# Turning tokens on VectorE, packing the gate into column groups, and starting expert tiles among the token tiles

## The chip, the cores and the metric

The kernel runs on one core of a Trainium2 chip. The metric is device time in microseconds (us) from launch to end; smaller is better. A core has TensorE (PE in the profile, its weight loads apart as PEld), VectorE (DVE), ScalarE (ACT), GpSimd (POOL) and SyncE (SP); the last three also issue DMA transfers, all of which share 16 DMA engines.

## The reference, cut to what matters

There are 64 samples of 64 channels by 1024 features. Each sample is multiplied by one of 16 small matrices, chosen by its condition. The result is read as 4096 tokens of 1024 features; a gate gives each token 8 logits, and the mean of the outputs of its two best experts is added to the input.

```python
W = L0_cond_weights[itok]                       # one 64x64 matrix per sample
y = einsum('bct,bcd->bdt', x, W)                # 64 x 64 x 1024: 4096 tokens
logits = y @ W_gate + b_gate                    # 8 experts
_, top_idx = top_k(logits, 2)
y_all = relu(einsum('bsd,edh->bseh', y, W_e) + b_e)   # 1024 -> 1024, per expert
out = x + take_along_axis(y_all, top_idx[..., None], axis=2).mean(axis=2)
```

## The kernel before, in words

The work is written out by hand for each engine; semaphores order it. There are two stages.

The **token stage** goes over 32 token tiles of 128 tokens, in 8 groups of 4. For tile n, SP loads 128 rows of x into one of 4 buffers (`rows`), PE multiplies them with a block-diagonal matrix of two samples' weights (`product`, L460, full float32), ACT copies the result to `ys` with its columns reordered (L663) and stores it to the scratch `y_dram`. PE transposes the tile, 8 blocks of 128x128 (L476); ACT and DVE split what comes out into a high and a low part (`high` L627, `low` L793); and for each group PE computes the gate logits from both parts (`gate`, L486 and L488), which ACT copies out (L631) and PE turns back so that tokens lie on partitions (`unstack`, L499). DVE chooses the two best experts of each token (`logits`, `choose`, `masks`), PE counts ranks (`ranks`), DVE turns ranks into addresses (`slots`), and POOL scatters the token numbers into a DRAM table of slots, one list per expert, with 8 indirect DMAs per group (`route`, L344).

The **expert stage** goes over tiles of 128 slots, expert by expert: 69 tiles for these inputs. POOL reads slot numbers and gathers the rows from `y_dram` with 4 indirect DMAs (`gather`, L371); DVE transposes 32x32 blocks (L924); ACT and DVE split into `a_hi` and `a_lo` (L693, L935); PE does 48 matmuls of 128x512 (`products`, L524: high by high, high by low, low by high); DVE adds the bias (L910), ACT applies relu and halves (L687), and POOL adds the rows onto `out`, which must hold x by then, with an accumulating indirect DMA (L397). The weights of an expert come in chunks (`raw`), split into `w_hi` and `w_lo` by ACT (L641) and DVE (L804), half an expert ahead of each tile where there is room.

Between the stages stand `EARLY` = 5 early tiles of expert 0. Their slots are filled before all tokens are routed: `FLOOR` makes expert 0 skip slots where it has fewer tokens than the early tiles need. Their slot numbers are read by small DMAs (L281 on SP, L681 on ACT), POOL fetches the rows with one indirect DMA (`early`, L359), ACT unfolds them (L652) and PE transposes them. x reaches `out` in two ways: SP stores 12 tiles from `rows` during the token stage (L243), two per group, and copies the other 20 from DRAM to DRAM, two tiles at a time, after the last load (`copy`, L267). POOL's first addition onto `out` (`scatter_early`, L385) waits for all of these.

Of the kernel before, what the change touches and what calls it, by code (L numbers as in the profile page):

```python
# [27 lines left out]
def build(nc, x, itok, cond_w, gate_w, gate_b, exp_w, exp_b, out, y_dram, table):  # L28
# [10 lines left out]
    STORED = 2  # L39
# [3 lines left out]
    EARLY = 5  # L43
    FLOOR = {NG - 5: EARLY - 2, NG - 4: EARLY - 1, NG - 3: EARLY}
# [3 lines left out]
    NL = NT + 4  # L48
# [3 lines left out]
    DQ = D // Q  # L52
    WARM = 40
# [8 lines left out]
    slots_at = table.rearrange("(i c) o -> i (c o)", i=R)  # L62
    slots_by = table.rearrange("(i c a) o -> i c (a o)", i=R, a=Q)
    w_rows = exp_w.rearrange("e (k p) h -> (e k p) h", p=P)

    with ExitStack() as ctx:
# [8 lines left out]

        w_hi = sb("w_hi", [P, 4 * HALF], F32R)
        w_lo = sb("w_lo", [P, 4 * HALF], F32R)
# [6 lines left out]
        idx_all = sb("idx_all", [P, COLS, Q], U32)  # L84
# [3 lines left out]
        first = sb("first", [P, EARLY], U32)  # L88
# [3 lines left out]
        part_n = sb("part_n", [P, 1])  # L92
        ident = sb("ident", [P, P])
# [4 lines left out]
        gb = sb("gb", [P, E])  # L98
        stack = sb("stack", [2 * E, E])
        rev = sb("rev", [P, E])  # L100
        rev_i = sb("rev_i", [P, E], I32)
        toks = sb("toks", [P, NTILE], U32)
        top = sb("top", [P, G])
        w12 = sb("w12", [P, 2, G])
        mask = sb("mask", [P, G, E], BF16)
        seen = sb("seen", [P, G + 1, E], BF16)
        rank_f = sb("rank_f", [P, 2, G])
        rank = sb("rank", [P, 2, G], I32)
        rank_tile = sb("rank_tile", [P, 2, G], I32)
        rank_row = sb("rank_row", [P, 2, G], I32)  # L110
        col = sb("col", [P, 2, G])
        short = sb("short", [P, 1])
        short_i = sb("short_i", [P, 1], I32)
        cnt_f = sb("cnt_f", [1, E])
        cnt_i = sb("cnt_i", [1, E], I32)
        ntile_i = sb("ntile_i", [1, E], I32)
        ntile = sb("ntile", [1, E])
        prefix = sb("prefix", [1, 2, 2 * E])
        jump = sb("jump", [1, E])
        warm = sb("warm", [1, 2])  # L120
        turned = ys
# [9 lines left out]
        spare = raw[0:R, 1, :].bitcast(U32)  # L131
# [3 lines left out]
        words = idx_all[:, :, :].rearrange("p c a -> p (c a)").bitcast(F32)  # L135
# [7 lines left out]
        L = word(G * E).rearrange("p (g e) -> p g e", g=G)  # L143
        L2 = word(G * E).rearrange("p (g e) -> p g e", g=G)
        eq = word(G * E).rearrange("p (g e) -> p g e", g=G)
        oh = word(2 * G * E).rearrange("p (r g e) -> p r g e", r=2, g=G)
        picked_at = word(2 * G * E)
        picked = picked_at.rearrange("p (r g e) -> p r g e", r=2, g=G)
        wg = picked_at.rearrange("p (k e) -> p k e", e=E)
        wg2 = a_hi[:, 1, 0:2 * KD * E].rearrange("p (k e) -> p k e", e=2 * E)  # L150
        adr = word(NG * 2 * G).bitcast(U32).rearrange("p (g r s) -> p g r s", g=NG, r=2)
# [3 lines left out]
        LT = words[0:2 * E, used[0]:used[0] + G * P]  # L155
        ge = ge_at.rearrange("p (t e) -> p t e", t=NL)
        assert used[0] - B + max(NL * (E - 1), B + G * P) <= COLS * Q
# [8 lines left out]
        psT = pb("psT", [P, KD, P])  # L166
        psG = pb("psG", [P, BANK])
        psR = pb("psR", [P, BANK])
        ranks_at, sums_at = slice(0, G * E), slice(2 * G * E, 3 * G * E)
        total_at = slice(G * E, G * E + E)  # L170

        def gate_side(w, g, s=None):
            at = w[:, (g % 2) * (G * D) + 2 * HALF:(g % 2 + 1) * (G * D) + 2 * HALF]
            at = at.rearrange("p (k c) -> p k c", k=KD)
            return at if s is None else at[:, :, s * P:(s + 1) * P]
# [8 lines left out]
        s_first = [sem(f"s_first{i}") for i in range(3)]  # L184
        s_yx = [sem(f"s_yx{i}") for i in range(2)]
        s_yg = [sem(f"s_yg{i}") for i in range(2)]
        s_cw, s_gw, s_gb = sem("s_cw"), sem("s_gw"), sem("s_gb")
        s_fill, s_spare, s_const, s_clr, s_dve = sem("s_fill"), sem("s_spare"), sem("s_const"), sem("s_clr"), sem("s_dve")
        s_bd0, s_bd, s_y, s_yc = sem("s_bd0"), sem("s_bd"), sem("s_y"), sem("s_yc")
        s_t, s_thi, s_tc = sem("s_t"), sem("s_thi"), sem("s_tc")  # L190
        s_gw2, s_g, s_LT, s_u = sem("s_gw2"), sem("s_g"), sem("s_LT"), sem("s_u")
        s_mask, s_rank, s_rr, s_adr, s_sched = sem("s_mask"), sem("s_rank"), sem("s_rr"), sem("s_adr"), sem("s_sched")
        s_hi, s_split, s_bias = sem("s_hi"), sem("s_split"), sem("s_bias")
        s_un, s_to = sem("s_un"), sem("s_to")
# [6 lines left out]
        STORES = range(1, NG - 1)  # L201
        left = [(0, 0), (0, 2)] + [(g, 0) for g in STORES] + [(NG - 1, 0), (NG - 1, 2)]
        assert 2 * len(left) + STORED * len(STORES) == NTILE

        SPLITS = {2: 0, 3: 2, 5: 4, 6: 6}
# [7 lines left out]
        def turns(t):  # L213

            n, half, m = t
            return half - (1 if m % 2 else 2)
# [12 lines left out]
        def place(n):  # L229

            return {NTILE - 1: NTILE, NTILE: NTILE - 1}.get(n, n)

        with nc.Block() as block:

            @block.sync
            def _(sp):
# [3 lines left out]
                def store(g, s):  # L240
                    sp.wait_ge(s_xin[s], g * 16 + 16)
                    n = g * G + s
                    sp.dma_start(out[n * P:(n + 1) * P, :], rows[:, s, :]).then_inc(s_xout[s], 16)  # L243

                def turn(g):
                    for s in range(G):
                        if g in STORES and s < STORED:
                            store(g, G - STORED + s)
                        sp.wait_ge(s_y, g * G + s + 1)
                        if g in STORES and s >= G - STORED:  # L250
                            sp.wait_ge(s_xout[s], (g - STORES[0] + 1) * 16)
# [799 lines left out]
```

## Time and profile before

| what | us |
|---|---|
| three runs: median (lowest to highest) | 924.61 (922.62 to 928.01) |
| the profiled execution | 925.29 |
| its span, first to last instruction | 923.6 |
| PE busy in the span | 893.4 |
| DVE, ACT, POOL busy | 408.6, 293.4, 500.4 |

The profiled execution takes 1.7 us more than its span. The mean granted TensorE clock is 0.985 of full speed. Times below count from the start of the span.

### The profile page before, as it was taken

To read this page: it belongs to the slowest core of one execution; us is meant where nothing else is said; L and a number is where in the kernel's file an instruction comes from. 1 tells how busy PE (TensorE), PEld (TensorE's weight loads), DVE (VectorE), ACT (ScalarE), POOL (GpSimd) and SP (SyncE) were. 2 spreads that over 40 slices of the span, in tenths; PEclk is the share of its full clock that TensorE was granted. 3 is DMA by queue.
4 is the path that set the end of the run, shared out by engine and by line. 5 is a ranking of instruction groups with operands and counts; after the bars stand their busy time and mean duration, and the time that the engine had idled before them with its cause. 6 is when DMAs were issued, how large, how long until landed. Compare 5 with 4: busy or idle time off the path is not lost.

```text
span 923.6 us, 16408 instructions
## 1 busy us (share of the span) xinstructions
PE 893.4 (97%) x3988; PEld 703.5 (76%) x3989; DVE 408.6 (44%) x600; ACT 293.4 (32%) x383; POOL 500.4 (54%) x549
## 2 busy tenths in 40 slices
PE   7899989999999999999999999999999999999992
PEld 5555546878888888888888888888888888888882
DVE  4376776346373337333733355335533553333320
ACT  6586852225152224111522142113321421111210
POOL 4036455457667555655565546654675475555420
PEclk9999997999999999999999999999999999999996
DMA  8999989958686449454764467545854745444422
GB/s 317 406 358 361 372 301 310 298 109 235 164 270 144 100 91 289 99 111 95 244 149 99 94 195 191 105 104 121 252 122 91 193 102 113 92 95 100 81 45 45
DMA packets 51391, 163.11 MB, mean 177 GB/s; under 512 B 14178, under 2 KB 14178, under 8 KB 51202
## 3 DMA queue, kind: packets, MB, share of 16 engines
q0 software_dynamic: 26480, 77.78, 39.1%
q1 hardware_dynamic: 18546, 67.65, 20.8%
q10 hardware_dynamic: 6336, 17.34, 4.8%
q8 instruction: 12, 0.20, 0.1%
q14 instruction: 17, 0.14, 0.0%
HBM read 102.28 MB, written 70.94 MB: 188 GB/s over the span
## 4 chain that ended last, share of the span: by engine, by line
PE 87%; DMA 4%; POOL 3%; issue 3%; SPq 0%; ACT 0%; DVE 0%; POOLq 0%; DVEq 0%
PE psO L524 78%; PE psO L460 5%; DMA rows<-in_x 3%; POOL slot_table L344 3%; PE psT L476 2%; PE psG L486 1%; PE psG L488 1%; DMA rows<-y_rows,first 1%; POOL rows L359 0%; PE psR L499 0%; DMA y_rows<-ys 0%; POOL out L397 0%; SPq L271 0%; DVE rows L910 0%; SPq L238 0%
## 5 line engine op out<-in xcount | busy, mean ns | idle before, releaser
L524 PE MATMUL psO<-w_hi,a_hi 128*128 (+1 forms) x1104 | 340.7, 390 | 0.3 <-issue 0.3
L524 PE MATMUL psO<-w_hi,a_lo 128*128 (+1 forms) x1104 | 340.2, 389 | 0.0
L524 PE MATMUL psO<-w_lo,a_hi 128*128 (+1 forms) x1104 | 340.1, 389 | 0.0
L371 POOL DMA_INDIRECT rows<-y_rows,idx_g x256 | 266.8, 1042 | 110.6 <-issue 53.2
L524 PEld LDWEIGHTS psO<-w_hi,a_lo 128*128 128x128 f32 x1104 | 207.3, 188 | 43.1
L524 PEld LDWEIGHTS psO<-w_lo,a_hi 128*128 128x128 f32 x1104 | 207.3, 188 | 42.9
L524 PEld LDWEIGHTS psO<-w_hi,a_hi 128*128 128x128 f32 x1104 | 206.8, 188 | 43.1 <-issue 0.7
L935 DVE TENSOR_TENSOR a_lo<-ys,a_hi 128x1024 fp32r<-128x1024 f32 x64 | 78.4, 1225 | 116.0 <-ACT a_hi L693 116.0
L687 ACT ACTIVATE rows<-rows 128x1024 f32<-128x1024 f32 x35 | 37.1, 1061 | 271.7 <-DVE rows L910 271.7
L687 ACT ACTIVATE ys<-ys 128x1024 f32<-128x1024 f32 x34 | 36.1, 1061 | 266.2 <-DVE ys L910 266.2
L344 POOL DMA_INDIRECT slot_table<-toks,idx_all x64 | 63.2, 988 | 80.5 <-DVEq L847 63.1
L910 DVE TENSOR_TENSOR rows<-psO,bias 128x1024 f32<-128x1024 f32 x35 | 42.9, 1225 | 133.2 <-PE psO L524 113.2
L910 DVE TENSOR_TENSOR ys<-psO,bias 128x1024 f32<-128x1024 f32 x34 | 41.6, 1222 | 134.6 <-PE psO L524 113.7
L397 POOL DMA_INDIRECT out<-rows,idx_s x32 | 60.5, 1889 | 38.5 <-POOL idx_s L393 16.5
L924 DVE STREAM_TRANSPOSE ys<-rows 128x1024 f32<-128x1024 f32 x64 | 79.2, 1237 | 4.5 <-DMA rows<-y_rows,idx_g 4.5
L804 DVE TENSOR_TENSOR w_lo<-raw,w_hi 128x1024 f32 x56 | 65.3, 1221 | 33.7 <-ACT w_hi L641 33.7
L397 POOL DMA_INDIRECT out<-ys,idx_s x32 | 56.1, 1753 | 42.3 <-ACT ys L687 20.1
L367 POOL COPY idx_g<-idx_all 128x4 uint32 x64 | 24.4, 381 | 88.4 <-issue 56.7
L693 ACT CAST a_hi<-ys 128x1024 fp32r<-128x1024 f32 x64 | 66.9, 1045 | 9.7 <-issue 9.5
L460 PE MATMUL psO<-rows,raw 128*128 128x512 f32 x128 | 62.8, 613 | 5.1 <-DMA rows<-in_x 4.0
L793 DVE TENSOR_TENSOR w_lo<-psT,w_hi 128x512 fp32r<-128x512 f32 x64 | 41.4, 686 | 42.9 <-ACT w_hi L627 42.1
L641 ACT CAST w_hi<-raw 128x1024 f32 x56 | 55.3, 1048 | 2.8 <-DMA raw<-in_L_ffn_W_e 2.8
(115 smaller groups left out, 418.6 us busy)
## 6 DMA issues: line engine op xcount, KB each, us to landing
raw<-in_L_ffn_W_e SPq DMA_DIRECT2D x56, 512.0 KB, 6.2
rows<-in_x SPq DMA_DIRECT2D x32, 512.0 KB, 7.8
y_rows<-ys ACTq DMA_DIRECT2D x32, 512.0 KB, 7.3
out<-rows SPq DMA_DIRECT2D x12, 512.0 KB, 6.7
bias<-in_L_ffn_b_e SPq DMA_DIRECT2D x8, 512.0 KB, 8.5
rows<-y_rows,idx_g POOLq DMA_INDIRECT x256
raw<-in_L_ffn_W_e POOLq DMA_DIRECT2D x4, 512.0 KB, 12.4
bias<-in_L_ffn_W_e POOLq DMA_DIRECT2D x4, 512.0 KB, 15.1
```

The lines of the kernel that those rows point to most:

```text
L344: pool.indirect_dma_start(out=table, out_offset=bass.IndirectOffsetOnAxis(ap=adr[:, g, r, s:s + 1], axis=0), in_=toks[:, n:n + 1], in_offs ...
L371: pool.indirect_dma_start(out=rows[:, slot, a * DQ:(a + 1) * DQ], out_offset=None, in_=y_parts, in_offset=bass.IndirectOffsetOnAxis(ap=idx ...
L397: pool.indirect_dma_start(out=out, out_offset=bass.IndirectOffsetOnAxis(ap=idx_s[:, m:m + 1], axis=0), in_=o_sb[m], in_offset=None, comput ...
L460: last = nc.tensor.matmul(psO[s % 2][:, h * BANK:(h + 1) * BANK], bd[:, s, :], rows[:, s, h * BANK:(h + 1) * BANK], start=True, stop=True)
L524: last = nc.tensor.matmul(psO[p][:, h * BANK:(h + 1) * BANK], a[:, p, k * P:(k + 1) * P], w[:, bass.ds(slot + (k * H + h * BANK), BANK)], ...
L641: nc.scalar.copy(w_hi[:, bass.ds(at, H)], raw[:, k, :]).then_inc(s_hi, 1)
L687: nc.scalar.activation(o_sb[m], o_sb[m], ACTF.Relu, scale=0.5).then_inc(s_out, 1)
L693: nc.scalar.copy(a_hi[:, m % 2, :], ys[:, m % 2, :]).then_inc(s_ahi, 1)
L804: V.tensor_tensor(w_lo[:, bass.ds(at, H)], raw[:, k, :], w_hi[:, bass.ds(at, H)], ALU.subtract).then_inc(s_split, 1)
L910: V.tensor_tensor(o_sb[m], psO[m % 2][:, :], bias[:, bass.ds((e % 2) * H, H)], ALU.add).then_inc(s_bo, 1)
L924: V.transpose(ys[:, p, :].rearrange("p (k a i) -> p k a i", k=KD, a=Q), rows[:, p, :].rearrange("p (a k j) -> p k a j", k=KD, a=Q)).then_i ...
L935: V.tensor_tensor(a_lo[:, p, :], ys[:, p, :], a_hi[:, p, :], ALU.subtract).then_inc(s_alo, 1)
```

## The change

- Tokens are no longer transposed by PE. DVE turns each tile in 32x32 blocks straight from `ys` (`turn_tokens`), one instruction of 128x1024, and neither ACT nor DVE splits the tile.
- The gate takes these blocks as they are: its weights are laid out block-diagonally (`wgb`, 32 blocks of 128x32), and 32 float32 matmuls of 128 columns per group go to four column groups of 32 of the array. `unstack` sums the four with one matmul against stacked identities and adds the gate's bias with a second. `logits` disappears, `choose` reads PSUM, and `ranks` takes over the running sums that `masks` made on DVE, with four small matmuls more.
- `EARLY` becomes 7. Early tile t must be full after group t (`less` skips slots where it is not). Its rows are fetched by 4 indirect DMAs of a quarter row, turned by DVE (`turn_early`), split by ACT and DVE. Early tiles 0, 1 and 2 (`MIXED` = 3) are computed among token tiles 20 to 31, two of 8 weight chunks after each token tile's product, into a PSUM buffer of their own (`psE`), their results kept in `o_first`, which lies in the region of `w_lo`.
- On SP the 12 stored tiles are now 20 to 31, each of whose buffers is loaded again only after its own store has landed; the ten copies go out one per token tile from tile 17 on; the small reads for early tile t stand at token tile 4t+12.
- In the table consecutive slots of an expert lie 1 KB apart (4 KB before); the whole table is read back as four 1 KB pieces per row, after the high part of early tile 6.
- DVE's first split of the next expert's weights waits until the first three early results are added onto `out`.

The constants, and the places in the loop over token tiles:

```diff
-    EARLY = 5
-    FLOOR = {NG - 5: EARLY - 2, NG - 4: EARLY - 1, NG - 3: EARLY}
+    EARLY = 7
+    MIXED = 3
...
+        STORES = range(5 * G, NTILE)
+        left = range(0, 5 * G, 2)
+        SPLITS = {2 * k + G + 1: k for k in range(KD)}
+        READS = {G * t + 3 * G: t for t in range(EARLY)}
+        FROM = {G * t + 3 * G + 2: t for t in range(EARLY)}
+        TURNS = {NTILE - 1 - G * MIXED + G * t: t for t in range(MIXED)}
+        TURNS[NTILE - 3] = MIXED
```

On SP, in the loop over token tiles:

```diff
+                for n in range(NTILE):
+                    if n in READS:
+                        read_first(READS[n])
+                    if n in STORES:
+                        store(n)
+                    if n < NTILE - G:
+                        sp.wait_ge(s_y, n + 1)
+                        if n in STORES:
+                            sp.wait_ge(s_xout[n % G], (n - STORES[0]) // G * 16 + 16)
+                        load(n + G)
...
+                    c = n - (STORES[0] - 3)
+                    if 0 <= c < len(left):
+                        copy(c)
```

On POOL, the order of routes and early fetches, and of the first gathers:

```diff
+                for g in range(2, NG):
+                    early(g - 2)
+                    route(g)
+                early(EARLY - 1)
...
                 scatter_early(0)
+                pool.wait_ge(s_idx, 1)
+                gather(tile(0, EARLY))
                 scatter_early(1)
+                gather(tile(0, EARLY + 1))
                 scatter_early(2)
```

On PE, the gate and the order of the work:

```diff
+                def gate(g):
+                    if g:
+                        pe.wait_ge(s_LT, g)
+                    pe.wait_ge(s_turn, g * G + G)
+                    for b in range(NB):
+                        j = b % Q
+                        last = nc.tensor.matmul(psG[j * R:(j + 1) * R, 0:P], wgb[:, b, :], turned[:, g % 2, b, :],
+                                                start=(b < Q), stop=(b >= NB - Q), skip_group_check=True,
+                                                tile_position=(0, j * R))
+                    last.then_inc(s_g, 1)
...
+                for n in range(NTILE):
+                    g = (n - G) // G
+                    product(n)
...
+                    if g >= 0 and n % G == 1:
+                        gate(g)
+                    if g >= 0 and n % G == 2:
+                        unstack(g)
+                    k = n - (NTILE - G * MIXED)
+                    if k >= 0:
+                        early_products(k // G, range(k % G * 2, k % G * 2 + 2))
+                    if g >= 0 and n % G == 3:
+                        ranks(g)
+                early_products(MIXED, hooks={2: lambda: gate(NG - 1), 4: lambda: unstack(NG - 1)})
+                early_products(MIXED + 1, hooks={1: lambda: ranks(NG - 1)})
```

On ACT, what stands before the reading of the table:

```diff
+                early_hi(MIXED + 3)
                 for g in range(NG):
                     act.wait_ge(s_sc[g], LAND)
...
+                    act.dma_start(ys[q * R:(q + 1) * R, 0, :].rearrange("p (a c) -> p a c", a=Q).bitcast(U32),
+                                  slots_by).then_inc(s_tab, 16)
```

On DVE, the turning, the order in the loop, and the wait before the first split of the next expert:

```diff
+                def turn_tokens(n):
+                    s, g = n % G, n // G
+                    dve.wait_ge(s_yc, n + 1)
+                    if g >= 2:
+                        dve.wait_ge(s_g, g - 1)
+                    V.transpose(turned[:, g % 2, :, s * R:(s + 1) * R],
+                                ys[:, s, :].rearrange("p (b i) -> p b i", i=R)).then_inc(s_turn, 1)
...
+                for n in range(NTILE):
+                    g = n // G - 1
+                    k = n - (NTILE - G * MIXED)
...
+                    if g >= 0 and n % G == 2:
+                        choose(g)
+                    turn_tokens(n)
+                    if g >= 0 and n % G == 3:
+                        slots(g)
...
+                    if k > 0 and k % G == 0:
+                        finish_early(k // G - 1)
+                finish_early(MIXED - 1)
...
+                finish_early(EARLY - 1)
+
+                dve.wait_ge(s_add, MIXED * 16)
                 ahead(EARLY)
```

## Rows read from the trace of the kernel before

**Rows 1.** The chain that ended last, in order of time: start, us, what.

```profile
116.25 0.23 PE psG L488
...
117.87 1.72 PE psO L460 x4
119.59 0.89 PE psT L476 x8
...
177.20 8.76 DMA rows<-y_rows,first
...
188.18 272.03 PE psO L524 x1200
460.49 446.38 PE psO L524 x1968
```

**Rows 2.** Two stretches: engine busy times, then granted PE clock, DMA share, GB/s.

```profile
20.00:40.00 20.00, 17.19 (x82) 9.85 (x80) 6.04 (x11) 12.59 (x26) 0.00 (x0) 1.00 1.03 418
140.00:160.00 20.00, 20.00 (x88) 13.24 (x87) 12.65 (x63) 4.36 (x7) 10.87 (x12) 0.80 0.98 312
```

**Rows 3.** PE in order of time at the end of the token stage.

```profile
128.95 1.96 PE L460 MATMUL psO<-rows,raw 128*128 128x512 f32 x4
...
136.28 1.16 PE L476 MATMUL psT<-ident,ys 128*128 128x128 f32 x8 [2.47 <-DVE w_lo L793]
```

**Rows 4.** ACT's and DVE's instructions of 128x1024, by line, first 210 us.

```profile
L663 ACT COPY ys<-psO 128x1024 f32<-128x1024 f32 x32 | 32.4, 1011 | 26.2 <-PE psO L460 26.1
...
L924 DVE STREAM_TRANSPOSE ys<-rows 128x1024 f32<-128x1024 f32 x2 | 2.5, 1245 | 4.5 <-DMA rows<-y_rows,idx_g 4.5
L910 DVE TENSOR_TENSOR rows<-psO,bias 128x1024 f32<-128x1024 f32 x2 | 2.4, 1224 | 4.6 <-PE psO L524 4.4 <-DVE tile_s L898 0.2
```

**Rows 5.** SP's and ACT's DMA issues in order of time: start, us, merged.

```profile
108.47 6.88 SPq L238 DMA_DIRECT2D rows<-in_x  x3
116.64 2.45 SPq L281 DMA_DIRECT2D first<-slot_table  x4
...
130.50 36.46 SPq L267 DMA_DIRECT2D out<-in_x  x10
...
177.73 1.73 ACTq L719 DMA_DIRECT2D idx_all<-slot_table  x4
```

**Rows 6.** DMA issues of the first 210 us: KB each, median us to landing.

```profile
rows<-in_x SPq DMA_DIRECT2D x32, 512.0 KB, 7.8
...
out<-rows SPq DMA_DIRECT2D x12, 512.0 KB, 6.7
...
out<-rows,first_to POOLq DMA_INDIRECT x2, 8.1
```

**Rows 7.** DVE between the stages, in order of time: start, us, [idle before].

```profile
142.18 0.19 DVE L809 TENSOR_TENSOR idx_all<-psR,gb 128x32 f32<-128x32 f32 x1 [0.49 <-PE psR L499]
...
145.30 0.75 DVE L827 TENSOR_TENSOR seen<-seen,mask 128x8 bf16<-128x8 bf16 x4
...
186.40 1.64 DVE L965 COPY idx_row<-idx_all 32x256 uint32<-32x256 uint32 x4 [8.04 <-DMA idx_all<-slot_table]
...
198.51 1.25 DVE L924 STREAM_TRANSPOSE ys<-rows 128x1024 f32<-128x1024 f32 x1 [4.46 <-DMA rows<-y_rows,idx_g]
...
213.78 4.64 DVE L804 TENSOR_TENSOR w_lo<-raw,w_hi 128x1024 f32 x4 [2.29 <-ACT w_hi L641]
```

**Rows 8.** POOL's indirect DMAs in order of time: start, us, [idle before].

```profile
142.20 0.97 POOL L344 DMA_INDIRECT slot_table<-toks,idx_all  x1 [0.30 <-issue]
...
171.00 0.97 POOL L344 DMA_INDIRECT slot_table<-toks,idx_all  x1 [0.30 <-issue]
...
177.20 0.99 POOL L359 DMA_INDIRECT rows<-y_rows,first  x1 [5.23 <-DMA first<-slot_table]
...
190.71 0.19 POOL L367 COPY idx_g<-idx_all 128x4 uint32 x1 [0.35 <-issue]
...
195.63 0.96 POOL L371 DMA_INDIRECT rows<-y_rows,idx_g  x1 [0.30 <-issue]
```

More of the change, by code:

```diff
@@ L238, in load, with store, read_first @@
                     sp.dma_start(rows[:, n % G, :], x_rows[n * P:(n + 1) * P, :]).then_inc(s_xin[n % G], 16)
[L240 to L251, printed above, removed]
-                        load((g + 1) * G + s)
+                def store(n):
+                    sp.wait_ge(s_xin[n % G], n // G * 16 + 16)
+                    sp.dma_start(out[n * P:(n + 1) * P, :], rows[:, n % G, :]).then_inc(s_xout[n % G], 16)
+                def read_first(t):
+                    sp.wait_ge(s_sc[t], LAND)
+                    for q in range(Q):
+                        sp.dma_start(read_at[q * R:(q + 1) * R, :, t:t + 1].bitcast(U32), slots_by[:, :, t:t + 1],
+                                     allow_slow_non_contiguous=True).then_inc(s_first[t], 16)
+                    sp.dma_start(first[:, t:t + 1].bitcast(U32), slots_at[:, t:t + 1],
+                                 allow_slow_non_contiguous=True).then_inc(s_first[t], 16)
                 def load_bias(e):
@@ L509, in ranks @@
-                    if g in FLOOR or g == NG - 1:
-                        last = nc.tensor.matmul(psR[:, total_at], ones, seen[:, G, :], start=True, stop=True)
-                    last.then_inc(s_rank, 1)
-                def products(t, e, slot, hooks={}):
+                    for a in range(Q - 1):
+                        nc.tensor.matmul(psR[:, (a + 1) * E:Q * E].rearrange("p (a e) -> p a e", e=E), ones,
+                                         mask[:, a:a + 1, :].to_broadcast([P, Q - 1 - a, E]), start=False, stop=False,
+                                         skip_group_check=True)
@@ L514, in products @@
+                def products(t, ps, e, slot, ks=range(KD), hooks={}):
                     n, half, m = t
                     p = m % 2
-                    for k in range(KD):
+                    for k in ks:
                         if k in hooks:
@@ L543, in all_products @@
                     slot = pe.snap((e % 2) * (2 * HALF))
[L544 removed]
+                    pe.wait_ge(s_alo, n + 1)
                     pe.wait_ge(s_split, e * KD + RAW)
                     pe.wait_ge(s_bo, n - 1)
[L547 to L563 removed]
+                    products(t, psO[m % 2], e, slot)
                 pe.wait_ge(s_const, 1)
@@ L567, in _ @@
                     nc.tensor.matmul(psO[0][:, 0:P], ones, before, start=True, stop=True)
-                product(0)
-                product(1)
-                transposes(0)
-                pe.wait_ge(s_gw2, 1)
-                for g in range(NG):
-                    turn(g)
-                gate(NG - 1, 0)
-                gate(NG - 1, 1)
-                ranks(NG - 2)
-                transposes(NTILE + 1)
-                early_products(0, {1: lambda: unstack(NG - 1), 5: lambda: ranks(NG - 1)})
@@ L945, in _ @@
-                to_out(first_to[:, 0:EARLY - 2], first[:, 0:EARLY - 2], behind[:, 0:EARLY - 2])
-                dve.sem_inc(s_to, 1)
-                logits(NG - 1)
-                choose(NG - 1, 0)
-                choose(NG - 1, 1)
-                masks()
-                slots(NG - 1)
-                schedule()
-                finish_early(0)
-                low(NTILE + 2)
-                finish_early(1)
-                low(NTILE + 3)
-                for c in range(3, EARLY):
-                    dve.wait_ge(s_first[c - 2], 16 * Q)
```

718 lines of the change are left out of this document (325 added, 393 removed).

## The prediction, as made before the changed kernel ran

> **What bounds the kernel now.** I read the chain of work that ended last first [rows 1]. From 188.2 us to the end it is PE alone in the expert products: 1200 and 1968 records, 3168 in all, which at 48 per tile are 66 tiles. So 188.2 is the start of the fourth tile (tile 3), and a tile takes 48 x 272.03 / 1200 = 10.88 us. Nothing in the change touches that pace. Tile 7 begins at 188.2 + 4 x 10.88 = 231.7 us and no tile waits after it. So one question decides: when can the new kernel run tile 7 and go on without waiting? Each microsecond later is a microsecond of the total.
>
> Number of tiles: the reference's inputs give expert 0 146, 268, 390, 528, 658, 778, 913 tokens after groups 0 to 6. An early tile t full after group t needs 128, 256, ... 896. No slot is skipped; there are 69 tiles in both kernels.
>
> Before 188.2 three things alternate. From 12 to 40 us DMA is the bound: 418 GB/s at a DMA share of 1.03 [rows 2], which I take as its ceiling. Then PE paces the tokens until product 31 at 129 to 131 us [rows 3]. Then the last groups' chain through DVE and POOL: the last scatter ends at 172.0 [rows 8], 41 us behind product 31, and the fetch for early tile 3 ends PE's last wait [rows 1]. In 140 to 160 us the granted clock is 0.80 [rows 2]: 8 us at 1.2 instead of 2.4 GHz, after waits of 1 to 2.5 us [rows 3].
>
> **Token tiles 0 to 19.** A group on PE costs now 4 products of 1.72, 4 x 0.89 for transposes, 16 gate matmuls of 0.23 [rows 1] and about 1 for small ones: 15.1 us. The transposes go (3.6); the splits on ACT and DVE go too. Added: 32 float32 matmuls of 128 columns. A product tile is two of 512 columns in 1.72, so 128 columns take 0.215, and 32 in sequence 6.9; if four column groups ran fully side by side, 1.7. No row shows column groups, so neither end can be excluded; I take the middle, 4.3. The Trainium skill, "TensorEngine Tiling (Array Packing)", Key Properties, says that tiles of the array operate independently; by that alone the gate costs 1.7 and the sum below comes out some 10 us lower; the same section says that a change of tiling mode drains the engine, which no row here prices. With 4.3 a group costs 12.4 on PE. DVE's turn of a tile is 1.25 and ACT's copy 1.01 [rows 4], both under PE's 3.1 per tile.
>
> The table's new spacing I cost at nothing: POOL still issues eight scatters of single words per group, and only the reading back, four pieces of 1 KB per row instead of one of 4 KB, could move; it lies on the path below, with 3 us to either side. The shorter choosing on DVE (14 short operations for 18) lies beside PE's products until the last group, where it is counted.
>
> PE's saving is mostly hidden, because DMA is not relieved. By the time product 19 is done the kernel has moved 24 loads and some 20 scratch stores of 0.52 MB, 4.2 MB of weights, 1.7 of constants and 2.1 of the first copies: 31 MB. At 418 GB/s that is 74 us behind the first load at 4: tile 20 at **78**.
>
> **Token tiles 20 to 31.** Two paths run side by side.
>
> PE: a group is now 6.9 + 10.9 (an early tile) + 4.3 + 1.2 = 23.3. At tiles 24 and 28 the next early tile needs the one buffer `psE` emptied, and DVE does that only after the new token tile is copied and turned: 1.01 + 1.25 + 1.22 [rows 4] and handoffs, 3.9 of idle PE. Product 31 ends at 78 + 23.3 + 27.2 + 23.8 = 152.3.
>
> SP: it reaches tile 20 at 78, waits there some 4 us for the landing of group 2's table entries and issues five small reads at 0.6 each [rows 5]: 85. Then eight turns in which it issues a store, waits until the store has landed (6.7 [rows 6]), issues the load and a copy (0.8): 8 x 7.5, and one more set of reads, 3. The last load is issued at 148, where before it was issued at 115 [rows 5]; its cover there was that stores were awaited two tiles later and the copies came after all loads. It lands within 5 (7.8 under full load [rows 6]), and product 31 ends at 148 + 5 + 1.7 = 154.7. I take **P = 155**, 24 us later than before, with three early tiles done beside it.
>
> **From P to tile 7.** Offsets from P. PE ends early tile 2 and ranks group 6 (3.4), DVE makes the slots (1.3) and empties `psE` (1.2); early tile 3 starts at 5.9. Two chunks, the last gate, two chunks, unstack: 2.7 + 4.3 + 2.7 + 0.5, to 16.1. `choose`: 18 short operations took 145.30 + 0.75 - 142.18 = 3.9 [rows 7], so 14 take 3.0. Turn, high and low part of tile 4: 3.5. A chunk and the ranks of group 7, 2.1; slots, 1.3; ten handoffs at 0.1: 27.0. Eight scatters at 1.27 [rows 8]: 37.2. Behind them in POOL's queue stands the fetch of early tile 6, now four indirect DMAs: 42.3. Landing: 1.9 after the last one in the quiet (198.51 - 196.59 [rows 7, 8]), 7.8 in the crowd (8.76 - 0.97 [rows 1, 8]); I take 4, for the copies are over: 46.3. Turn and high part: 48.6.
>
> Only then does ACT read the table. Before, its four reads were issued at 177.7, six us behind the last scatter, and used at 186.4: 8.7 [rows 5, 7]. So 57.3, and 0.8 for the index arithmetic: 58.1. The gather of tile 7 takes 5.9 [rows 8] and lands 1.9 later: 65.9; turn, high, low 3.8: tile 7 at **69.7**. PE has finished early tile 6 at 60.7 and waits 9.
>
> Tile 8: DVE first waits until three additions onto `out` have landed. The second is issued at 64.0 behind the gather; the third behind the next gather and the second's landing (8.1 [rows 6]) at 72.3, landed 80.4. Behind that wait in DVE's queue: four weight splits, 4.6 [rows 7], and tile 8's low part, 1.2, so 86.3, where PE is free at 80.6. Tile 9 needs the other half of expert 1, whose buffers come free only then: about 2 us more. Tile 9 at 99.2, so tile 7 would have begun at 99.2 - 2 x 10.88 = **77.4** had nothing waited.
>
> **Sum.** 155 + 77.4 = 232.4 against 231.7: +0.7 us on the profiled 925.3, that is **926** (the median of the runs is 924.6). PE's lead of three early tiles is spent: 24 us on a later last load, the rest in front of tiles 7 to 9. Bounds: landing of the fetch -2 to +4, table -3 to +3, second half 0 to 5, P from 148 to 163; own range 915 to 936.
>
> **Rivals.**
> *Faster: groups side by side and DMA never slack.* The gate at 1.7 brings PE's path to 144.5 and the last gate 2.6 earlier. The bytes ahead of the last load, 54 MB, need only 133 us at 418 GB/s, so P = 145 is possible if a store lands in 5.4 instead of 6.7. For it: DMA ran at its ceiling with mixed traffic [rows 2]. Against: copies alone moved 10.5 MB in 36.5 us [rows 5], 287 GB/s. 145 + 74.8 - 231.7 = -12: **913**, 899 to 920.
>
> *Slower: a store behind a copy.* On SP a store is issued right after a 1 MB copy. A copy took 3.65 [rows 5], a load, a store and a scratch store 1.25 each at 418 GB/s: 7.4 of transfer, and with 2 of latency that nothing fills, 9.4 per turn. P = 170: +16, **941**, 930 to 950. It decides from 8.0 us per turn on. For it: SP waits in every turn with little queued. Against: 6.7 was measured among queued loads. The Trainium skill, "DMA: Bandwidth & Descriptors", Queues, rings and completion order, says that one queue's descriptors are consumed in ring order; by that a store waits for the copy ahead of it, and this rival's time would hold.
>
> *Slower: gate in sequence, clock down.* 6.9 instead of 4.3, four times on the path, and 4 us lost at half clock behind each of the two waits for `psE`, as behind the 2.5 us wait in rows 3 and 2: PE's P is 168, offset 80, +16: **941**, 930 to 948. For it: a gate matmul with 8 or 16 output columns takes 0.23 for 512 columns [rows 1], no less than a full one.
>
> That the change does not do what it says (early tiles not fetched by tile 20) I hold unlikely: group 0's table has 13 tiles' time for it.
>
> **Chances.** The forecast 0.38, the faster one 0.30, store behind copy 0.20, gate in sequence 0.12. A measurement of this kernel can tell about 0.5% from no change, 4.6 us: 920 to 929. The forecast's case splits 0.11 faster, 0.19 same, 0.08 slower; the faster case gives 0.27 and 0.03 same; the two slower ones 0.29 and 0.03 same. Faster 0.38, same 0.25, slower 0.37. Cutting one in ten at each end of these cases gives 902 to 944.
>
> **What would show it.** In the profile after: products of token tiles 24 to 31 waiting for their loads, 7 to 8 us apart; SP's store waits near 6 us, eight times; gate matmuls' spacing, 0.05 or 0.21; 3 to 4 us of idle PE at tiles 24 and 28; the last route ending 37 behind product 31; PE idle some 9 us before tile 7 with the table's read behind early tile 6's high part, and some 6 before tile 8 under DVE's wait for additions. I am wrong if the last load is issued before 140 (SP's step failed), if tile 7 starts without a wait, or if the products no longer take 10.88 per tile.

## The result, and the profile after

| what | before | after |
|---|---|---|
| median of ten runs each (lowest to highest), us | 924.55 (922.62 to 928.75) | 955.47 (948.13 to 959.70) |
| the profiled execution, its span | 925.29, 923.6 | 957.33, 955.6 |
| start of tile 9 | 253.5 (231.7 + 2 x 10.88) | 284.28 |

After / before is 1.0326, with an interval of 1.0294 to 1.0357: slower by 31 us, and outside the predicted range. The chain that ended last (start, us, what) answers to [rows 1]:

```profile
143.78 9.33 DMA out<-rows
154.14 9.03 DMA out<-rows
164.18 9.68 DMA out<-rows
173.93 3.55 DMA rows<-in_x
177.52 3.78 PE psO L490 x4
...
231.16 5.94 DMA ys<-slot_table
...
284.28 655.24 PE psO L540 x2880
```

From 284.28, 2880 records are 60 tiles at 10.92 us, against 10.88 before, and tile 9 starts 30.8 us later. So nearly the whole loss (32.0 us between the spans) lies ahead of tile 9. The chain names it: stores of x from `rows`, 5 to 12 us each and mostly 9, one behind the other, then a load, then product 31. SP's issues in time, which answer to [rows 5], show the turn (start, us; L269 is the store, L265 the load that waits for it, L292 the copy):

```profile
90.21 0.52 SPq L269 DMA_DIRECT2D out<-rows  x1
97.42 0.33 SPq L265 DMA_DIRECT2D rows<-in_x  x1
...
123.32 0.52 SPq L292 DMA_DIRECT2D out<-in_x  x1
123.89 0.58 SPq L269 DMA_DIRECT2D out<-rows  x1
133.13 0.34 SPq L265 DMA_DIRECT2D rows<-in_x  x1
133.51 0.54 SPq L292 DMA_DIRECT2D out<-in_x  x1
134.10 2.87 SPq L275 DMA_DIRECT2D read_at<-slot_table  x4
137.01 0.42 SPq L277 DMA_DIRECT2D first<-slot_table  x1
137.48 0.43 SPq L269 DMA_DIRECT2D out<-rows  x1
142.36 0.33 SPq L265 DMA_DIRECT2D rows<-in_x  x1
...
173.93 0.33 SPq L265 DMA_DIRECT2D rows<-in_x  x1
```

The store at 123.89, right behind a copy, holds its load back for 9.2 us; the one at 137.48, with 4 us of small reads between copy and store, for 4.9. Over all twelve stores, the median landing was 9.2 us, where [rows 6] had 6.7 (KB each, median us to landing, first 210 us); for the eight that a load waits for, SP stood still for 67.1 us in all (us in total, times, longest):

```profile
rows<-in_x SPq DMA_DIRECT2D x32, 512.0 KB, 6.6
...
out<-rows SPq DMA_DIRECT2D x12, 512.0 KB, 9.2
```

```profile
SPq L309 <- DMA out<-rows: 67.1, 8, 11.3
```

PE in time (in brackets its idle time before, and what ended it) answers to [rows 3]:

```profile
79.74 3.78 PE L490 MATMUL psO<-rows,raw 128*128 128x512 f32 x4 [0.91 <-DMA rows<-in_x]
87.29 1.08 PE L540 MATMUL psE<-w_hi,a_hi 128*128 128x512 f32 x2 [3.76 <-DVE a_lo L900]
...
93.56 1.95 PE L501 MATMUL psG<-turned,wgb 128*32 128x128 f32 x64
...
116.43 1.19 PE L540 MATMUL psE<-w_hi,a_hi 128*128 128x512 f32 x2 [5.95 <-DVE o_first L879]
...
177.52 3.78 PE L490 MATMUL psO<-rows,raw 128*128 128x512 f32 x4 [4.16 <-DMA rows<-in_x]
...
250.65 1.22 PE L540 MATMUL psO<-w_hi,a_hi 128*128 x2 [6.46 <-DVE a_lo L917]
266.61 0.72 PE L540 MATMUL psO<-w_hi,a_hi 128*128 x2 [2.87 <-DVE a_lo L917]
284.28 1.22 PE L540 MATMUL psO<-w_hi,a_hi 128*128 x2 [6.51 <-DVE a_lo L917]
```

Three things are to be seen. First, the gate of a group, 64 records of 32 matmuls, takes 1.95 us. Second, a product takes up to 3.78 us after a wait (not after each: 1.98 at 136.44, after 2.9) and 1.9 otherwise, and the first matmuls of an early tile are slowed likewise (1.08 and 1.19 for two, later 0.62): the granted clock was 0.81 in 80 to 100 and 0.82 in 160 to 180 us, the two levels being 2.4 and 1.2 GHz, as [rows 2] showed at 0.80. DMA had some room here (busy share in the last column but one, after the clock; then GB/s), where [rows 2] had a share of 1.03:

```profile
80.00:100.00 20.00, 16.24 (x100) 9.79 (x101) 7.98 (x12) 4.20 (x8) 13.36 (x13) 0.81 0.90 341
...
160.00:180.00 20.00, 13.30 (x75) 8.20 (x64) 7.73 (x19) 2.50 (x4) 0.50 (x1) 0.82 0.71 246
```

Third, tiles 7, 8 and 9 each wait (the last three of PE's rows). DVE and POOL at that place answer to [rows 7] and [rows 8]; the turn of a token tile, to [rows 4] (count | busy, mean ns):

```profile
L776 DVE STREAM_TRANSPOSE turned<-ys 128x1024 f32<-128x1024 f32 x32 | 39.3, 1239 | 42.6 <-ACT ys L628 40.3 <-DVE seen L813 1.4 <-DVE from_q L866 0.6
```

```profile
260.45 4.63 DVE L796 TENSOR_TENSOR w_lo<-raw,w_hi 128x1024 f32 x4 [3.79 <-ACT w_hi L647]
...
272.75 1.25 DVE L906 STREAM_TRANSPOSE ys<-rows 128x1024 f32<-128x1024 f32 x1 [6.54 <-DMA rows<-y_rows,idx_g]
...
278.01 4.63 DVE L796 TENSOR_TENSOR w_lo<-raw,w_hi 128x1024 f32 x4 [2.32 <-ACT w_hi L647]
282.56 1.22 DVE L917 TENSOR_TENSOR a_lo<-ys,a_hi 128x1024 fp32r<-128x1024 f32 x1
```

```profile
226.54 1.63 POOL L421 DMA_INDIRECT out<-o_first,first_to  x1 [0.30 <-issue]
239.95 1.01 POOL L407 DMA_INDIRECT rows<-y_rows,idx_g  x1 [0.81 <-POOL idx_g L403]
...
252.73 1.61 POOL L421 DMA_INDIRECT out<-o_first,first_to  x1 [0.30 <-issue]
259.45 1.56 POOL L421 DMA_INDIRECT out<-ys,first_to  x1 [5.11 <-DMA out<-o_first,first_to]
...
262.62 1.09 POOL L407 DMA_INDIRECT rows<-y_rows,idx_g  x1 [0.90 <-POOL idx_g L403]
```

POOL issues the first addition at 226.5 and then nothing until the indices come; the third goes out at 252.7 and the fourth when that has landed, at 259.45; DVE's first split, which waits for the third too, starts at 260.45 (the profile names ACT's high part, which began at 257.9 and so was there by 259). Only behind the fourth addition comes the gather of tile 9, and DVE's turn of that tile stands idle 6.5 us for it.

### The profile page after: what moved, and what is told of

Read it like the earlier page. It is cut to its first block, busy times and chain, and to the rows that moved or that the text cites. A ratio compares the mean times of both kernels' runs of the same rounds, so it can differ in the third digit from the quotient of the medians.

```text
span 955.6 us, 16377 instructions
## 1 busy us (share of the span) xinstructions
PE 869.3 (91%) x4088; PEld 684.3 (72%) x4089; DVE 407.2 (43%) x522; ACT 256.4 (27%) x309; POOL 511.0 (53%) x560
## 4 chain that ended last, share of the span: by engine, by line
PE 73%; DMA 13%; DVE 4%; issue 3%; POOL 3%; SPq 1%; ACT 1%; ACTq 1%; DVEq 0%; POOLq 0%
PE psO L540 69%; DMA out<-rows 8%; PE psO L490 2%; PE psE L540 1%; POOL rows L407 1%; DMA wgc<-wgc 1%; DMA bias<-in_L_ffn_W_e 1%; DMA slot_table<-toks,idx_all 1%; POOL slot_table L379 1%; DMA y_rows<-ys 1%; PE psG L501 1%; DMA ys<-slot_table 1%; DMA rows<-y_rows,idx_g 1%; SPq L275 0%; DMA raw<-in_L_cond_weights 0%
## 5 line engine op out<-in xcount | busy, mean ns | idle before, releaser
L540 PE MATMUL psO<-w_hi,a_hi 128*128 (+1 forms) x1040 | 323.6, 393 | 20.5 <-DVE a_lo L917 15.8
L540 PE MATMUL psO<-w_lo,a_hi 128*128 (+1 forms) x1040 | 322.4, 391 | 0.0
L540 PE MATMUL psO<-w_hi,a_lo 128*128 (+1 forms) x1040 | 321.9, 391 | 0.0
L407 POOL DMA_INDIRECT rows<-y_rows,idx_g x248 | 255.6, 1030 | 108.1 <-issue 53.3
L540 PEld LDWEIGHTS psO<-w_hi,a_hi 128*128 128x128 f32 x1040 | 196.3, 189 | 62.9 <-issue 17.1
L540 PEld LDWEIGHTS psO<-w_lo,a_hi 128*128 128x128 f32 x1040 | 196.9, 189 | 41.1
L540 PEld LDWEIGHTS psO<-w_hi,a_lo 128*128 128x128 f32 x1040 | 196.4, 189 | 41.1
L490 PE MATMUL psO<-rows,raw 128*128 128x512 f32 x128 | 73.4, 710 | 22.3 <-DMA rows<-in_x 15.4
L490 PEld LDWEIGHTS psO<-rows,raw 128*128 128x128 f32 x128 | 26.2, 221 | 51.1 <-issue 25.0
L393 POOL DMA_INDIRECT raw<-y_rows,from_q x28 | 27.1, 968 | 61.0 <-DVEq L867 53.7
```

What stands on the lines that cost most here:

```text
L407: pool.indirect_dma_start(out=rows[:, slot, a * DQ:(a + 1) * DQ], out_offset=None, in_=y_parts, in_offset=bass.IndirectOffsetOnAxis(ap=idx ...
L490: last = nc.tensor.matmul(psO[n % 2][:, h * BANK:(h + 1) * BANK], bd[:, s, :], rows[:, s, h * BANK:(h + 1) * BANK], start=True, stop=True)
L540: last = nc.tensor.matmul(ps[:, h * BANK:(h + 1) * BANK], a[:, p, k * P:(k + 1) * P], w[:, bass.ds(slot + (k * H + h * BANK), BANK)], star ...
```

## The experiments

Theory A: SP's turn (issue a store behind a 1 MB copy, wait for its landing, load) lost the time. Theory B: the bytes moved among the token tiles. Theory C: PE's own path is nearly as late, through waits for `psE` and the clock behind them. Theory D, later: the hand-off is bound by work other than POOL's order. In each case the starts of product 31 and of tile 9 are compared, from one profile each; 177.5 and 284.3 are those of the changed kernel. Kernels whose token stage is the same differ in product 31 by up to 3 us (177.5 and 174.8; 152.7 and 155.7 below), so a shift of that size says nothing.

**Copies behind the last load.** The ten copies leave the turns.

```diff
-                    c = n - (STORES[0] - 3)
-                    if 0 <= c < len(left):
-                        copy(c)
-                for t in range(NTILE // G - 3, EARLY):
-                    read_first(t)
+                read_first(EARLY - 2)
+                for c in range(6):
+                    copy(c)
+                read_first(EARLY - 1)
+                for c in range(6, len(left)):
+                    copy(c)
```

> The changed kernel with its ten copies issued behind the last load instead of one per token tile. Theory A (SP waits for each store's landing before it issues the next load, and a 1 MB copy issued just ahead of the store makes that landing 9 us): store waits fall from 8.4 to about 4 us, a turn from 10 to 6, product 31 ends near 155 instead of 181, total 925 to 932. Theory B (the transfers themselves fill the DMA engines; 10 us is what 2.6 MB cost): the same bytes less 10.5 MB ahead of the last load, also a turn of 6 to 6.5, total 930 to 935; A and B part only in the kernel that issues stores early. Theory C (PE's waits for the early tiles' one buffer are the bound and SP only follows): total stays above 945.

940.99 against 928.22 of before on that chip, 1.0138 (1.0099 to 1.0177). The edit moves nothing else, and the stores landed in 5.6 us, median, instead of 9.2:

```profile
out<-rows SPq DMA_DIRECT2D x12, 512.0 KB, 5.6
```

The last load went out at 138.5 instead of 173.9, but product 31 came at 164.0, 13.5 earlier only, and waited for no row. None of the theories alone had this (product 31 done near 155 and 925 to 932 by A, 930 to 935 by B, above 945 by C). PE waited 6 us twice for `psE`:

```profile
118.38 1.19 PE L541 MATMUL psE<-w_hi,a_hi 128*128 128x512 f32 x2 [5.96 <-DVE o_first L880]
...
147.28 1.19 PE L541 MATMUL psE<-w_hi,a_hi 128*128 128x512 f32 x2 [5.96 <-DVE o_first L880]
```

**No store that a load waits for.** Only tiles 28 to 31 are stored, 14 copies follow the last load (their place is that of the edit before, and is not shown).

```diff
-        STORES = range(5 * G, NTILE)
-        left = range(0, 5 * G, 2)
+        STORES = range(7 * G, NTILE)
+        left = range(0, 7 * G, 2)
```

> The changed kernel with no store in the loop whose landing a load waits for: tiles 0 to 27 reach the output by 14 copies behind the last load, tiles 28 to 31 by stores. Theory A: turns follow PE, product 31 ends where PE's own path ends, 145 to 152; the copies last some 50 us and may hold the first additions back by 5 us; total 920 to 930. Theory B: as the kernel with the copies last less 4 MB, 3 to 5 us faster than it. Theory C: above 945.

947.66, 1.0205 (1.0148 to 1.0262). Product 31 came at 163.1, as with the copies last: with eight awaited stores fewer PE's path is the same, so it holds the end of the token stage (product 31 ended at 164.9, where Theory A wanted 145 to 152). The run is 7 us slower than the run before it, and these lie in the hand-off: 14 copies run until early tile 6 is fetched. Its rows were turned at 215.6 instead of 212.0 and the table used at 227.2 instead of 220.8; the first addition went out at 216.0 instead of 210.5; tile 9 starts at 274.4 instead of 267.9.

**Each store two tiles ahead.** The same bytes, copies at their place; only the wait lies elsewhere.

```diff
-                    if n in STORES:
-                        store(n)
+                    if n + 2 in STORES:
+                        store(n + 2)
```

> The changed kernel with each store issued two token tiles earlier, the same transfers in nearly the same places: only the time between a store's issue and the wait for it grows. Theory A: the wait is covered, a turn falls from 10 to the 7.4 us that its bytes take, product 31 ends near 160, total 932 to 938. Theory B: the bytes set the pace, total 951 to 956.

941.79, 1.0147 (1.0111 to 1.0183); product 31 at 164.7, tile 9 at 269.6. A store now took 12.0 us to land, and no load waited for one. The DMA engines were full (share 1.01 in 80 to 150 us), but no product behind product 20 waited for rows: so far the bytes were not the pace (the time is nearer to A's 932 to 938 than to B's 951 to 956), and the same two waits for `psE` are left.

**The gate in one column group.** All 32 matmuls go one after the other into the same 32 rows of PSUM, and `unstack` reads these alone (not shown).

```diff
-matmul(psG[j * R:(j + 1) * R, 0:P], wgb[:, b, :], turned[:, g % 2, b, :],
-       start=(b < Q), stop=(b >= NB - Q), skip_group_check=True, tile_position=(0, j * R))
+matmul(psG[0:R, 0:P], wgb[:, b, :], turned[:, g % 2, b, :],
+       start=(b == 0), stop=(b == NB - 1), skip_group_check=True)
```

> The changed kernel with all 32 gate matmuls of a group in one column group of 32, one sum instead of four: measures what the column groups are worth. A gate took 1.9 us for 64 records in the changed kernel. If column groups ran side by side, in sequence it is 6.9 us. Theory A: hidden behind SP's turns in the loop, only the last gate counts, total plus 4 to 6 us (959 to 962). Theory C (PE is the bound of tiles 20 to 31): three gates more on the path, plus 18 to 20 us. If the 1.9 us come from the matmuls' size alone: no change at all, gate stays 1.9.

976.77, 1.0533 (1.0487 to 1.0578). A gate takes 7.17 us instead of 1.95:

```profile
80.22 7.17 PE L501 MATMUL psG<-turned,wgb 128*32 128x128 f32 x64
...
93.81 1.96 PE L490 MATMUL psO<-rows,raw 128*128 128x512 f32 x4
...
193.50 1.88 PE L490 MATMUL psO<-rows,raw 128*128 128x512 f32 x4
```

The column groups do run side by side. Product 20 slips from 79.7 to 93.8: of 4 x 5.2 = 20.9 us of PE work added ahead of it, 14.1 show. DMA's bound on these tiles hid some 7 us, no more. From product 20 to product 31 three gates more, 15.7 us, are added, and only 1.9 show (99.7 us instead of 97.8), for here PE, which waits for no row any more, holds the pace in place of SP's turns: with the stores ahead PE's path over these tiles took 84.2 (80.46 to 164.70), and 84.2 + 15.7 is 99.9. So the total fits Theory C's 18 to 20 us better than Theory A's 4 to 6, but the loss lies ahead of product 20, where neither had put it.

**Another order of additions and table reads.** POOL issues the first two additions before it waits for the indices; ACT reads the table ahead of early tile 6's high part (not shown).

```diff
                 scatter_early(0)
+                scatter_early(1)
                 pool.wait_ge(s_idx, 1)
                 gather(tile(0, EARLY))
-                scatter_early(1)
-                gather(tile(0, EARLY + 1))
                 scatter_early(2)
+                gather(tile(0, EARLY + 1))
                 scatter_early(3)
```

> The changed kernel with another order behind the token stage only. POOL issues the first two additions of early results before it waits for the table's indices (there it stood idle for about 10 us), the third right behind the gather of tile 7, the fourth behind the gather of tile 8; ACT issues the reads of the table ahead of the high part of early tile 6. The token stage is untouched, so product 31 must stay at 181 in any theory. Theory A (SP's turn lost the time, and behind product 31 the queues merely follow in the predicted steps, with POOL's order the last of them): the third addition lands about 9 us earlier, the table comes some 3 to 4 earlier, tile 8 starts 8 to 9 us earlier and tile 9 with it: 945 to 949. Theory D (the hand-off is bound by work that this order does not touch: the last route, the landing of the gathers, the weights of the second half expert): tile 9 within 2 us of the changed kernel, 953 to 956.

946.66, 1.0217 (1.0177 to 1.0257). Product 31 came at 174.8; counted from its start, the third addition followed after 65.6 us instead of 75.2, tile 7 after 72.0 instead of 73.1, and tile 9 after 98.8 instead of 106.8. So POOL's order does hold the hand-off, and D is ruled out; of the token stage this run says nothing, for its edit lies behind it.

```profile
222.88 1.63 POOL L421 DMA_INDIRECT out<-o_first,first_to  x1 [0.31 <-issue]
229.37 1.60 POOL L421 DMA_INDIRECT out<-o_first,first_to  x1 [4.87 <-DVEq L963]
...
240.38 1.61 POOL L421 DMA_INDIRECT out<-o_first,first_to  x1 [3.29 <-DMA out<-o_first,first_to]
```

**Taking the early result out first, and this with the other edits.** `finish_early` goes ahead of `choose` and `turn_tokens` at tiles 24 and 28; alone, then with the stores ahead, then with the new order too.

```diff
+                    if k > 0 and k % G == 0:
+                        finish_early(k // G - 1)
                     if g >= 0 and n % G == 2:
                         choose(g)
                     turn_tokens(n)
...
-                    if k > 0 and k % G == 0:
-                        finish_early(k // G - 1)
```

> The changed kernel with one thing moved on VectorE: at token tiles 24 and 28 the early result is taken out of psE (and the bias added) ahead of the choosing and the turn of that token tile, and no longer behind them. PE's waits for psE (6.0 and about 3) must shrink to below 1 us. SP keeps its store behind the copy. Theory A (SP's round trip of about 10 us per turn sets the loads, PE's waits are hidden in it): product 31 moves by less than 3 us from 181, the waits turn up as waits for rows, 952 to 956. Theory C (PE's path sets the end of the token stage too): product 31 8 to 12 us earlier, 943 to 947.

> Both edits of the token stage together: each store issued two token tiles ahead of the load that waits for it, and the early result taken out of psE ahead of the choosing and the turn. With the store ahead alone the time was 941.8 and product 31 stood at 164.7, with two waits of 6 us for psE and half clock behind each. Theory C (with SP's turn gone, PE's waits for psE and the half clock behind them are all that is left over my PE path): product 31 at 148 to 153, 926 to 931, that is level with the kernel before. Theory A alone (nothing but the store's turn was lost): product 31 stays near 164 because loads or DVE hold it, 938 to 942.

> All three edits: store two tiles ahead, early result out of psE first, and the new order of additions and table reads behind the token stage. If the three losses are independent (SP's turn, the waits for psE, POOL's and ACT's order), the gains add: about 14 + 13 + 8 us off 955, so 916 to 922, faster than the kernel before by 0.5 to 1%. If the order behind the token stage is bound by other work (Theory D), it stays where the two edits of the token stage bring it, 926 to 931.

Alone 951.79, 1.026 (1.0212 to 1.0307), product 31 at 172.5: between the two theories, and 2.3 us from the run before, whose token stage is unchanged. With the stores ahead 939.19, 1.0125 (1.0081 to 1.0168), where Theory C wanted 926 to 931. All three: 931.26, 1.0068 (1.0038 to 1.0098), where 916 to 922 was expected. The edit had not taken the wait away:

```profile
117.69 0.93 PE L540 MATMUL psE<-w_hi,a_hi 128*128 128x512 f32 x2 [4.83 <-DVE o_first L879]
...
145.68 1.19 PE L540 MATMUL psE<-w_hi,a_hi 128*128 128x512 f32 x2 [4.84 <-DVE o_first L879]
```

In DVE's queue ahead of `finish_early` stood still the slots, the turn of the next early tile, a wait for ACT's high part, and the low part. So these runs did not test Theory C. They show the new order again, 0.0057 of the ratio between the second and the third (uncertain by some 0.005), though here the additions, each behind the landing of the one before, became late next, for PE had to wait at tile 12 too:

```profile
295.39 1.22 PE L540 MATMUL psO<-w_hi,a_hi 128*128 x2 [3.76 <-DVE a_lo L917]
```

**Early result out as soon as it is done.** `finish_early` at tiles 23, 27 and 31, ahead of the slots; the next early tile turned at 22 and 26, its low part at 23 and 27. With the stores ahead; with the new order besides; with the copies last in place of the stores ahead; and alone.

```diff
-        TURNS = {NTILE - 1 - G * MIXED + G * t: t for t in range(MIXED)}
-        TURNS[NTILE - 3] = MIXED
+        TURNS = {NTILE - 1 - G * MIXED: 0, NTILE - 10: 1, NTILE - 6: 2, NTILE - 3: MIXED}
...
-                    if k >= 0 and k % G == 0:
-                        early_lo(k // G)
+                    if k == 0:
+                        early_lo(0)
+                    if k > 0 and k % G == G - 1 and k // G < MIXED - 1:
+                        early_lo(k // G + 1)
...
+                    if k > 0 and k % G == G - 1:
+                        finish_early(k // G)
                     if g >= 0 and n % G == 3:
                         slots(g)
```

> Each store two token tiles ahead, as before, and now everything that PE waited for at token tiles 24 and 28 moved ahead: the early result is taken out of psE as soon as its last products end (at tiles 23, 27 and 31, ahead of the slots), the next early tile is turned at tiles 22 and 26 and its low part made at 23 and 27. In the run that only put the taking out ahead of the turn, PE still waited 4.8 us twice, because turn, high part and low part of the next early tile stood between. Theory C (these waits and the half clock behind them are what is left over my PE path): the two waits fall below 1 us, product 31 at 148 to 153, 926 to 930. Theory A alone (loads hold the end of the token stage once PE is quick): product 31 stays at 160 or later with waits for rows, 936 to 940.

> The same with the new order of additions and table reads. Against the run of all three edits (931.3) the token stage should end some 12 us earlier by Theory C. If all that follows is tied to product 31: 918 to 922, faster than the kernel before by some 0.5%. If the row of additions onto the output, one behind the landing of the other at 7 to 10 us each, holds tile 12 as in that run (a wait of 3.8 us there), the gain is the same, since the row begins earlier too, so the time tells only whether the token stage's gain arrives. By Theory A alone: 928 to 932.

> The same as the run before it, but with the stores at their place and the ten copies behind the last load instead. With the old order behind psE, copies last and store ahead gave the same (941.0 and 941.8), since PE held both. With PE quick, SP's remaining store waits (6.9 us at most, 39.9 in all) can hold the loads again: product 31 2 to 8 us later than in the run with the stores ahead, or the copies, landing up to 30 us later, hold the first addition: 920 to 930. If neither matters it is within 2 us of that run.

> The changed kernel with only the earlier taking out of psE and the earlier turn and low part of the next early tile; SP, POOL and ACT as in the changed kernel. With the stores ahead the same edit gave 12.9 us (941.8 to 928.9). If SP's turn and PE's waits lie side by side, and the later of the two sets the end of the token stage (the theory that the runs so far leave standing), SP's ten-microsecond turns hold the loads here: the waits for psE fall to about 1 us, waits for rows take their place, product 31 stays at 174 to 179, and only the quicker start of early tile 3 (some 3 us) shows: 948 to 953. If the two losses simply add, 12 to 13 us come off: 942 to 944.

| kernel | us | ratio to before | product 31 | tile 9 |
|---|---|---|---|---|
| stores ahead, early out | 928.92 | 1.0041 (1.0021 to 1.0062) | 152.7 | 253.7 |
| and the new order | 920.89 | 0.9950 (0.9929 to 0.9971) | 155.7 | 248.6 |
| copies last, early out, new order | 916.65 | 0.9904 (0.9875 to 0.9932) | 149.9 | 244.9 |
| early out alone | 951.10 | 1.0256 (1.0214 to 1.0298) | 176.9 | 278.3 |

With the stores ahead the waits for `psE` fell to 1.1 and 2.3 us, product 31 came 12.0 us earlier (164.7 to 152.7) and the ratio fell from 1.0147 to 1.0041, 9.8 us: Theory C.

```profile
110.97 0.70 PE L539 MATMUL psE<-w_hi,a_hi 128*128 128x512 f32 x2 [1.09 <-DVE o_first L878]
...
135.65 1.19 PE L539 MATMUL psE<-w_hi,a_hi 128*128 128x512 f32 x2 [2.30 <-DVE o_first L878]
```

Alone, the same edit moved product 31 by 0.6 (177.5 to 176.9), for PE waited for rows instead; the 6.5 us of its ratio come with an early tile 3 that starts at 184.8 instead of 188.5 and with what follows it:

```profile
149.33 0.70 PE L539 MATMUL psE<-w_hi,a_hi 128*128 128x512 f32 x2 [0.51 <-DVE o_first L878]
159.09 3.78 PE L489 MATMUL psO<-rows,raw 128*128 128x512 f32 x4 [6.77 <-DMA rows<-in_x]
```

So the two losses lay side by side, the later one setting the end of the token stage. It is product 31 that tells this; the two ratios alone (0.0106 and 0.0070 less, each uncertain by some 0.005) would not. The third kernel of the table beats both the changed one and the one before. I had expected it level with the second or up to some us slower, since its loads wait for stores again. It was faster: without copies among them its loads landed in 4.1 us in 80 to 150 us, against 13.1 in the second, where DMA was full (share 1.02) and products 27 and 28 waited 1.5 and 1.3 us for rows. So with PE quick, the bytes of Theory B do seem to cost something: 4.2 us between these two, though the place of the stores differs as well.

## Why the prediction was wrong

The step that failed is SP's path to the last load, "eight turns in which it issues a store, waits until the store has landed (6.7 [rows 6]), issues the load and a copy (0.8): 8 x 7.5". That SP's turns set the last load was so; the term of the sum was mis-sized: 6.7 was the landing of a store among loads [rows 6], and here a copy of 1 MB stood ahead of it. SP issued its first store at 90.2 instead of 85 and its last load at 173.9 instead of 148; from one load to the next it took 9.2 to 13.0, the least with small reads between copy and store. P was 181.3 (177.52 + 3.78) instead of 154.7, rounded to 155: 5.2 from the start, 20.7 from the turns, -1.4 from the landing (3.6 instead of 5), 2.1 from product 31 at the low clock. It is the second rival, "a store behind a copy", whose 9.4 us per turn gave 941; the turns were longer still. The Trainium skill, "DMA: Bandwidth & Descriptors", Queues, rings and completion order, has the descriptors of a queue consumed in ring order on each DMA engine; 9.2 right behind a copy, 4.9 with 4 us between, and 5.6 with the copies moved away agree with it. They would also agree with a copy and a store that merely share the DMA engines: no run issues the copies from another queue, so which of the two lengthens the landing stays open. That the awaited landing, and not the bytes, set the loads' pace here is what the stores ahead show.

The second step that failed was hidden behind the first: PE's own path, 152.3. With the stores ahead it ended at 164.70 + 1.88 = 166.6, 14 us late, although the gate was dearer in my sum by 4.3 - 1.95 = 2.35 per group. The wait for `psE` was 6.0 instead of 3.9, for I counted the copy, the turn and the taking out, and not the next early tile's turn, high and low part in the same queue; the first early tile waited 3.7 for its low part, which the sum had at nothing; product 20 began 2.5 us late (80.46 instead of 78); and behind the longer waits the two chunks that follow, or the product, ran partly at 1.2 GHz, 1.8 to 2.4 us more each. This last I had given to a rival alone (the third, whose gate in sequence did not come).

Point by point, the rest:

- Tile 20 at 78: 79.7. But PE lay not far below DMA's bound; only 7 us of PE work fit into the slack, as the gate in one group showed.
- The gate, 4.3 with 1.7 and 6.9 as ends: 1.95. Its two ends were near (1.95 side by side, 7.17 in sequence), the middle was not. The Trainium skill, "TensorEngine Tiling (Array Packing)", Key Properties, lets tiles of the array operate independently, and 7.17 against 1.95 agrees.
- The hand-off from P, predicted and measured: early tile 3 at 5.9 and 7.2; early tile 6 landed at 46.3 and 46.8 (228.06); the table used at 57.3 and 55.8 (237.12); tile 7 at 69.7 and 69.4; the end of DVE's wait for the additions at 80.4 and 79.2; tile 8 at 86.3 and 85.3; tile 9 at 99.2 and 103.0. Only the last is off: I gave the other half of expert 1's weights 2 us, and their split came 13 us behind the first (260.45 + 4.63 to 278.01). Their data were not late; in DVE's queue the turn of tile 9 stood ahead, which waited for a gather behind the fourth addition. In the run with the new order that wait was gone, and tile 9 waited 1.0 us.
- The table's spacing at nothing: the read was used 7.4 us after its issue (229.71), where [rows 5, 7] gave 8.7.
- The signs: SP's store waits were eight, but 8.4 us each on the mean (67.1 in all) and not near 6; none of the three by which I would have been wrong came; the one on the last load watched for it too early, and it came too late.
- The faster rival needed a store landing in 5.4 us. Without copies the landing was 5.6 and P was not 145, since PE held it.

In sum: +0.7 predicted, 26.3 from P and 3.8 from the way from P to tile 9 make 30.8, which is the shift of tile 9.

## What to carry to other kernels

When a wait for a transfer is put on the path, price it with what its own queue holds ahead of it, not with its usual landing; moving the issue two steps ahead of the wait cost nothing and took the ratio from 1.0326 to 1.0147. When two paths end near each other (here 13 us apart: 177.5, and 164.7 once SP's was gone), work out both with all that stands in each engine's queue, and test an edit for either with the other one removed: the same edit moved product 31 by 0.6 us alone, less than the spread between profiles, and by 12.0 with the stores ahead. An order that leaves POOL or DVE waiting on one thing while another is ready is cheap to turn round (928.92 to 920.89 here).

## What the runs showed of the hardware

- 32 float32 matmuls of 128 columns into 32 output rows took 1.95 us over four column groups and 7.17 us in one.
- A 512 KB store landed in 5.6 us (median) without copies in the queue, 9.2 with copies of 1 MB issued just ahead of most of them, and 12.0 with stores and copies queued deeper.
- Product 31 took 3.78 us after 4.2 us of waiting for its rows, where the same four records took 1.88 us in runs in which they waited for nothing (copies last; stores ahead).
- With copies among the loads and DMA full (share 1.02), a load landed in 13.1 us (median, 80 to 150 us), with the copies behind them, at a share of 0.84, in 4.1.
